# Moving the query spread and the length-mask expansion of seven streams from VectorE to GpSimd in an eight-core decoder stack

### What does this kernel compute?

```python
def _mha(x, kv, Wq, Wk, Wv, mask, causal):        # layer 0
    m = mask[:, None]
    Q = jnp.einsum('bsd,hdk->bhsk', x, Wq) * m
    K = jnp.einsum('bsd,hdk->bhsk', kv, Wk) * m
    V = jnp.einsum('bsd,hdk->bhsk', kv, Wv) * m
    energy = jnp.einsum('bhsk,bhtk->bhst', Q, K)
    lengths = jnp.sum(energy[:, :, 0, :] != 0, axis=-1)
    energy = jnp.where(cols[None, None, None, :] >= lengths[:, :, None, None], -jnp.inf, energy)
    if causal:
        energy = jnp.where(cols[None, :] > cols[:, None], -jnp.inf, energy)
    score = jax.nn.softmax(energy / jnp.sqrt(dk), axis=-1)
    ...
z = _mha(x, x, Wq1, Wk1, Wv1, mask0, causal=True)
x1 = _layernorm(x + z, ln1_g, ln1_b)
z = _mha(x1, context, Wq2, Wk2, Wv2, mask1, causal=False)
```

### Which lines change?

`first_q` and the last step of `lengths` go to GpSimd for seven of the eight pairs of site and stream (all but site 0, stream 0, which has `LEN_N` 1). VectorE keeps the flags and the count, and for these seven compares the 64 key positions with the count into `late`; GpSimd multiplies `late` with `late_of`, broadcast to 128x512. The list ORDER is the same. `scaled`, `down_sum` and `compared` become views of `att` in place of buffers of their own.

```diff
+        late = att[:, 1, 2 * P:2 * P + T]
-        scaled = sb("scaled", [P, 2, D])
-        down_sum = sb("down_sum", [P, D])
-        compared = sb("compared", [P, NT * NE])
+        scaled = att[:, :, 0:P]
+        down_sum = att[:, 0, 2 * P:3 * P]
+        compared = att[:, 0, 6 * P:6 * P + NT * NE]
...
 # TensorE, scores
-                                pe.wait_ge(len_masked, LEN_N[(a, s)])
+                                if LEN_N[(a, s)] > 1:
+                                    pe.wait_ge(len_masked_pool, LEN_N[(a, s)] - 1)
+                                else:
+                                    pe.wait_ge(len_masked, 1)
...
 # TensorE, lengths
-                        pe.wait_ge(first_q_done, LEN_N[(a, s)])
+                        if LEN_N[(a, s)] > 1:
+                            pe.wait_ge(first_q_pool, LEN_N[(a, s)] - 1)
+                        else:
+                            pe.wait_ge(first_q_done, 1)
...
 # VectorE
-                    elif kind == "first_q":
+                    elif kind == "first_q" and LEN_N[step[1:]] == 1:
...
+                        if LEN_N[(a, s)] > 1:
+                            if LEN_N[(a, s)] > 2:
+
+                                dve.wait_ge(len_masked_pool, LEN_N[(a, s)] - 2)
+                            link(nc.vector.tensor_reduce(count[:], flags[:], X_AXIS, ALU.add))
+                            nc.vector.tensor_scalar(late, K("iota"), count[:], None, ALU.is_ge).then_inc(counted, 1)
+                            continue
...
 # GpSimd
+                    elif kind == "first_q" and LEN_N[step[1:]] > 1:
+                        a, s = step[1:]
+                        ring.wait_read(pool, ("q", a, s, "q"))
+                        before = [x for x, n in LEN_N.items() if n == LEN_N[(a, s)] - 1][0]
+                        ring.wait_filled(pool, ("lengths",) + before)
+                        q0 = qT[:, s * SW:(s + 1) * SW:T].rearrange("p (b o) -> p b o", o=1)
+                        nc.gpsimd.tensor_tensor(
+                            first_q[:], K("head_of_all").rearrange("p (o h) -> p o h", o=1).to_broadcast([P, SB, 32]),
+                            q0.to_broadcast([P, SB, 32]), ALU.mult).then_inc(first_q_pool, 1)
+                    elif kind == "lengths" and LEN_N[step[1:]] > 1:
+                        a, s = step[1:]
+                        pool.wait_ge(counted, LEN_N[(a, s)] - 1)
+                        if a > 0:
+                            wait_scores(pool, NU * (a - 1) + 2 * s + 2)
+                        nc.gpsimd.tensor_tensor(
+                            len_mask[:, s, :].rearrange("p (x k) -> p x k", k=T),
+                            late.rearrange("p (o k) -> p o k", o=1).to_broadcast([P, 2 * HG, T]),
+                            K("late_of").rearrange("p (x o) -> p x o", o=1).to_broadcast([P, 2 * HG, T]),
+                            ALU.mult).then_inc(len_masked_pool, 1)
```

More of the change, by code:

```diff
@@ L541, in decoder_stack @@
         len_masked = sem("len_masked")
+        first_q_pool = sem("first_q_pool")
+        counted = sem("counted")
+        len_masked_pool = sem("len_masked_pool")
         exp_done = sem("exp_done")
@@ L1488, in _ @@
                                 dve.wait_ge(raw_done, RAW_N[("ffn_down", r, u)] - 1)
-                            nc.vector.tensor_tensor(down_sum[:], bank[:, 0:D], ROW("down_b0"), ALU.add)\
+                            nc.vector.tensor_tensor(down_sum, bank[:, 0:D], ROW("down_b0"), ALU.add)\
                                 .then_inc(ring.read(step), 1)
                             ring.wait_read(dve, step)
-                            nc.vector.scalar_tensor_tensor(raw[:, u, :], down_sum[:], tok_mask[:, 0, u:u + 1],
+                            nc.vector.scalar_tensor_tensor(raw[:, u, :], down_sum, tok_mask[:, 0, u:u + 1],
                                                            res[:, u, :], ALU.mult, ALU.add).then_inc(raw_done, 1)
@@ L1608, in _ @@
                         link(nc.vector.tensor_tensor(first_of[:], first_of[:], tiles_of[:], ALU.add))
-                        of_tile = compared[:].rearrange("p (t e) -> p t e", e=NE)
+                        of_tile = compared.rearrange("p (t e) -> p t e", e=NE)
                         link(nc.vector.tensor_tensor(of_tile, over(first_of[:], NT, True), over(K("iota", 0, NT), NE, False),
```

### Where does the old version spend its time?

The page is one execution under the profiler, slowest core; times in us unless marked ns, Lnnn a source line. Parts: engine busy times, 40 slices in busy tenths (PEclk is TensorE's granted clock), DMA queues, the critical chain, the costliest instruction groups (busy, mean ns, idle before and its releaser), DMA issues. The chain is left out here.

```text
span 568.5 us, 18798 instructions; the slowest of 8 cores (563.0 to 568.5 us)
## 1 busy us (share of the span) xinstructions
PE 525.4 (92%) x7494; PEld 415.2 (73%) x7494; DVE 435.5 (77%) x1081; ACT 335.3 (59%) x703; POOL 248.7 (44%) x354
## 2 busy tenths in 40 slices
PE   6879789999999999999999899899989998899995
PEld 4556556686878787787887677678866777688995
DVE  4988988878877966786865989996688899743773
ACT  2567686554545335353534548668888885636772
POOL 0145646522110302221379985756735343540652
PEclk9999999999999999999999999999999999899999
DMA  7734102000002000000000412210000000021213
GB/s 157 192 86 150 39 2 95 2 3 2 2 1 68 2 1 3 2 3 1 2 2 2 149 39 77 85 44 7 2 3 3 3 2 3 20 52 32 72 51 109
DMA packets 12229, 22.31 MB, mean 39 GB/s; under 512 B 2616, under 2 KB 9152, under 8 KB 11440
## 3 DMA queue, kind: packets, MB, share of 16 engines
q1 hardware_dynamic: 11152, 19.05, 12.1%
q0 software_dynamic: 992, 2.06, 1.1%
HBM read 18.52 MB, written 3.88 MB: 39 GB/s over the span
## 5 line engine op out<-in xcount | busy, mean ns | idle before, releaser
L1693 POOL TENSOR_SCALAR rstd<-stat 128x2 f32<-128x2 f32 x52 | 11.8, 227 | 218.1 <-DVE stat L1266 217.2
L1136 ACT ACTIVATE pT<-work 128x512 f32<-128x512 f32 x128 | 69.0, 597 | 53.5 <-PE work L867 52.7
L1401 DVE TENSOR_REDUCE top<-sc 128x16 f32<-128x1024 f32 x64 | 76.4, 1217 | 8.9 <-PE sc L845 5.7
L1414 DVE TENSOR_TENSOR probs<-sc,top 128x1024 f32<-128x1024 f32 x64 | 77.4, 1215 | 3.0 <-PE work L867 2.5
L1127 ACT ACTIVATE probs<-probs 128x1024 f32<-128x1024 f32 x64 | 66.9, 1055 | 13.0 <-DVE probs L1414 12.6
L867 PE MATMUL work<-const,probs 128*128 128x128 f32 x512 | 67.8, 276 | 4.6 <-ACT probs L1127 4.2
L1717 POOL TENSOR_SCALAR rows_out<-raw,stat,rstd 128x128 f32<-128x128 f32 x88 | 70.2, 806 | 2.4
L867 PEld LDWEIGHTS work<-const,probs 128*128 128x128 f32 x512 | 56.2, 141 | 11.9 <-ACT probs L1127 6.4
L1317 DVE TENSOR_SCALAR keys<-work,col 128x256 f32<-128x256 f32 x64 | 30.7, 483 | 22.9 <-PE work L760 22.8
L760 PE MATMUL work<-hT,w_sb 128*128 128x256 f32 x192 | 48.2, 383 | 0.0
L1082 ACT ACTIVATE keys<-work,col 128x256 f32<-128x256 f32 x64 | 30.2, 474 | 28.7 <-PE work L760 28.6
(11 more groups left out here) (190 smaller groups left out, 1148.2 us busy)
## 6 DMA issues: line engine op xcount, KB each, us to landing
w_sb<-weights SPq DMA_DIRECT2D x9, 512.0 KB, 3.7
w_sb<-weights SPq DMA_DIRECT2D x2, 1024.0 KB, 8.5
w_sb<-weights SPq DMA_DIRECT2D x1, 2048.0 KB, 7.7
row<-rows SPq DMA_DIRECT2D x1, 1344.0 KB, 11.9
w_sb<-weights SPq DMA_DIRECT2D x1, 1280.0 KB, 5.5
xs<-no_rows SPq DMA_DIRECT2D x4, 315.9 KB, 3.8
c_tok<-xs SPq DMA_DIRECT2D x19, 66.5 KB
probs<-ys SPq DMA_DIRECT2D x3, 256.0 KB, 3.6
```

Of the source, the lines that this page charges most:

```text
L1136: nc.scalar.activation(pT[:, u % 2, 4 * half:4 * half + 4, :], bank, ACT.Copy)\
L1401: nc.vector.tensor_reduce(top[:, u % 2, :].rearrange("p (g j) -> p g j", g=RG), shift_operands(u)[0], X_AXIS, ALU.max).then_inc(max_done, 1)
L1414: nc.vector.tensor_tensor(probs4, S4, top4, ALU.subtract).then_inc(scores_read, 1)
```

### How fast was the old version?

| | before |
|---|---|
| median of 3 runs | 568.89 us (568.45 to 572.7) |
| profiled execution, its own time | 570.32 us |
| its span (slowest of 8 cores; all 563.0 to 568.5) | 568.5 us |
| busy over the span | PE 92%, VectorE 77%, ScalarE 59%, GpSimd 44% |
| busy between 15 and 90 us, of 75 us | PE 62.8, VectorE 66.4, ScalarE 52.4, GpSimd 37.4 us |
| busy between 90 and 150 us, of 60 us | PE 57.7, VectorE 49.5, ScalarE 31.5, GpSimd 21.8 us |
| reciprocal deviation of a stream on GpSimd | 0.23 us (L1693) + 0.72 us (L1694) |

### Faster or slower?

The edit cost 4.2% of the run time.

| | before | after |
|---|---|---|
| median | 568.77 us (4 runs) | 593.57 and 592.95 us |
| ratio | | 1.042 (95% interval 1.036 to 1.048) |
| slowest core of the profiled execution | 568.5 us | 591.8 us (cores 582.3 to 591.8) |
| mean granted clock of TensorE, by core | 0.991 to 0.999 | 0.973 to 0.988 |

The kernel is slower by 4.2%, about 24 us. By the median of the eight cores, and not the slowest, both dies are later: 563.8 us before and 585.2 after on the first, 567.2 and 585.5 on the second.

The account below looks back on a forecast made before the run. It took VectorE as tighter than TensorE in the touched stretch, with GpSimd's list order deciding. Its terms, 4.0 + 3.2 + 2 + 1 - 3, gave +7 to +8 us: 576.5 us, range 571 to 583 us.

Parts of the forecast that it names:

- two blocked masks: GpSimd's list holds lengths:0.3 behind rstd:0.1 and lengths:1.2 behind rstd:1.0; TensorE stands still for 4.0 and 3.2 us.
- other late masks: Masks coming late elsewhere than at those two places add 1 us.
- VectorE's saving: Seven query spreads and cheaper mask steps take 6.4 us off VectorE, of which perhaps 3 us lies on the path.
- waits for norms: Stream 1 of the second site holds up norms behind it on GpSimd by about 2.5 us, adding 2 us.
- Which engine bounds the stretch: From roughly 10 to 95 us TensorE and VectorE are both mostly busy, VectorE the tighter, so removing its work helps.
- Is GpSimd too slow for this work?: Each of seven expansions on GpSimd takes about 1.07 us, so every mask comes at least 0.3 to 0.5 us later.
- No slack behind it: TensorE, nearly full after the touched stretch, has little slack to give the lost time back.

### Why the forecast had the right direction and a third of the size

**What happened.** The kernel went from 568.8 to 593.3 us. The main cause is the expansion of the length masks on GpSimd, and within it two masks, those of stream 3 of the first site and stream 2 of the second, that stand in GpSimd's list behind a reciprocal deviation for which statistics of VectorE must come first. TensorE stood still for 6.7 and 4.0 us for them, and ran at the lower clock afterwards. With all seven expansions back on VectorE the kernel took 571.1 us. With only these two back it took 576.8 and 582.1 us. With the two merely moved ahead of those reciprocal deviations on GpSimd, and not one instruction less, it took 582.1 us.

**The steps that failed.** The forecast's sum was 4.0 + 3.2 us for two blocked masks, 2 us for norms, 1 us for other late masks, less 3 us for VectorE's saving. It had no term for the clock and none for what the spread does in GpSimd's queue, and it counted a saving that did not come. On core 5, between the first scores and those of the second layer, TensorE's time shows them one by one:

| | forecast | measured |
|---|---|---|
| two blocked masks | 7.2 | 10.7 (6.7 + 4.0) |
| waits for norms | 2 | 3.7 (0.5 to 4.2) |
| waits for the other masks | 1 | 1.8 |
| the same products at a lower clock | none | 7.8 (76.1 to 83.9) |
| VectorE's saving | -3 | -1.1 at most (all other waits of TensorE) |
| a stop of core 5 in the kernel before alone | none | -2.2 |
| sum | 7.2 | 20.7 |

**Which engine bounds the stretch: the saving did not come through.** The forecast took 7 x 0.9 = 6.4 us off VectorE and counted 3 us of it. VectorE was busy 5.4 us less (435.5 to 430.1 us), as the compare took 0.30 us and not 0.2. But in front of the first blocked mask TensorE gained nothing by it. From the score products of the stream before it got to that mask in 7.4 us on core 2 of the kernel before and in 7.6 us on core 5 of the changed one. It stood there from 39.6 us on core 4 until 46.65.

**The blocked masks: right in mechanism, wrong in size, and lucky in the moment.** The forecast had the first mask at about 46.8 us and 4.0 us of standstill behind it, the second mask at 79.5 us and 3.2 us. The stops were 6.7 and 4.0 us on core 5, and 7.1 and 4.4 us on core 4, where the record of one product is missing. The first mask came at 46.1 us on core 4 and 46.5 on core 5, close to the forecast, but by two errors that cancel. The starting times had been read off core 4, where TensorE had stood still for 2.24 us shortly before, which six of the eight cores did not (at most 0.43 us). So its 42.87 and 45.24 us were too late, and the distance between them, 2.4 us, was shorter than the 3.0 us of core 2. And the reciprocal deviation in front of the mask was to come 0.6 us earlier; counted from the scores of the stream before, GpSimd began it after 12.1 us in place of the 10.4 of core 2, 1.7 us later. With the spread alone put back on VectorE it began after 9.8 us, 0.6 earlier as forecast, and the stop was 4.4 us. So the blocked mask alone makes a first stop of 4.4 us, and the spread on GpSimd adds 2.3. The second stop came 10 us later than forecast, as the time lost before it is in it, and was 0.8 us longer on core 5.

**The clock: left out altogether.** This is the largest missing term. The granted clock was 0.56 between 40 and 50 us, where TensorE worked 3.4 of 10 us, and 0.71 between 90 and 100 us. Four mask products took 1.86 us in place of 1.02. Behind a smaller wait of 1.51 us for a norm, 32 products of the next site (L764) took 8.86 us on core 5 where they had taken 7.33; on core 4, behind the same wait, they took 7.37. With TensorE kept at work through most of both stops, and the masks as late as ever, the kernel took 585.5 to 588.5 us, 5 to 8 us less than 593.3, and the median of its cores was 2.5 to 4.3 us lower; it was not run beside the changed kernel. In the trace of the changed kernel the same products took 7.8 us longer on core 5, the slowest, and 3.3 us longer on core 4. The kernel before held a sign of it: on core 5 the granted clock was 0.87 between 40 and 50 us, behind the stop of 2.24 us. The Trainium skill, in "TensorE: Matmul & The Clock Gate", section "What's actually happening", says that two states of the clock are to be seen, 2.4 GHz on a busy engine and 1.2 GHz on an idle one. The trace agrees: 1.86 against 1.02 us is close to two to one, and means such as 0.56 are stretches that hold mostly the lower level.

**The norms held up on GpSimd: right, and repeated.** The forecast gave 2 us for a norm that TensorE already waited for. That wait grew from 0.53 to 2.07 us, 1.5 us more. Two more, of 0.58 and 1.51 us, came around 110 us. On core 5 TensorE's waits for norms rose from 3.6 to 6.6 us over the whole span.

**The other late masks: too low.** The forecast allowed 1 us. With the two worst expansions on VectorE and five on GpSimd, the kernel was still 6 to 11 us above the one with all seven back. The four waits for masks that are left add up to only part of it, 2.7 us; the norms behind them and the clock (0.83 from 70 to 80 us) go with them. How the rest splits was not isolated.

**The spread: not priced at all.** With the expansions on VectorE and only the spreads on GpSimd the kernel took 571.1 us, some 3 us over the kernel before; the buffers made into views of att are in these 3 us. With the expansions on GpSimd, putting the spreads back gave 5.7 us (593.3 to 587.6), because the spread waits for queries at the head of GpSimd's queue and so delays the residual rows that VectorE waited 2.48 us for, ahead of the very statistics that the first blocked mask waited for. The first stop was 4.4 us without it.

**Is GpSimd too slow for this work?** The expansion took 1.05 us there, as forecast, against 0.75 to 0.78 us on VectorE for compare and expansion together. That difference, seven times 0.3 us and the compare, is not what cost 24 us. Position in the queue was worth 11 us at unchanged durations. The Trainium skill states in "PSUM — Partial Sum Buffer", section "Engine vs sequencer instructions", that the queues of ScalarE, VectorE and GpSimd are strictly first in, first out. The trace agrees: VectorE's part of the first blocked mask was ready at 39.2 us and the expansion began at 45.42, straight after the reciprocal deviation.

**No slack behind it: right on the slowest core.** There the delay was 19.7 us at the first scores of the second layer and 19.6 us at 280 us. Core 4 was 17.0 us late at the same scores and 13.8 us at its end.

### What carries over to other kernels?

When a step moves to another engine that takes its work in one fixed order, read in that engine's timeline what stands ahead of the step and what that waits for; here two steps moved past an unrelated reciprocal deviation gave back 11 of 24 us. A wait is the distance from the arrival of the waiting engine to the release, and both have to be moved; read both from several cores, as a stop that only two of eight cores had, here 2.24 us, shifts them. Then add the clock: a stop of TensorE of some microseconds also slows the products after it, here by 7.8 us on the slowest core and 3.3 on another.

### What did the runs show of the hardware?

That more work on TensorE made the kernel faster was not expected: 38 products that nobody reads, 8.5 us of them, lay in stops of 6.7 and 4.0 us and brought the time from 593.3 to 585.5 to 588.5 us, as the clock stayed at 1.00. The filling paid only where it started at once. One that waited 2.98 us for its bank found the clock already down (0.66 from 40 to 50 us), took 9.1 us, and gained nothing; in the same run one of 32 products that waited for nothing left the mask products behind it at 1.04 us. And a short wait was enough on some cores: on core 5 a mean of 0.83 was granted from 110 to 120 us after waits of 0.58 and 1.51 us and one of 0.55 between them, on core 4 1.00 after waits of 0.59 and 1.52.
